# First attention: maxima of two heads turned together, first scores three heads ahead, keys in three buffers

## The chip, the cores and the metric

The kernel runs on the 8 NeuronCores of one Trainium2 chip, two cores to each of 4 batch entries. The metric is device time in microseconds of the slowest core. A core has five engines that run their own instruction streams and meet at semaphores: TensorE (PE in the rows; PEld are its weight loads), VectorE (DVE), ScalarE (ACT), GpSimd (POOL) and SyncE (SP), which here issues the DMAs.

## What is computed

The reference is a small transformer: patch and text embedding, a differential attention (`_L0_attn_ref`), a ternary-weight feed-forward part, a second attention and a second feed-forward part. The change lies in the first attention, over S = 709 tokens (1 + 196 + 512), 32 query heads of depth 16, 8 key and value heads:

```python
k = jnp.repeat(k, 2 * NQ // NKV, axis=1)
v = jnp.repeat(v, NQ // NKV, axis=1)
scores = jnp.einsum('bhqd,bhkd->bhqk', q, k) / math.sqrt(HD)
scores = jnp.where(causal, scores, -jnp.inf)
aw = jax.nn.softmax(scores, axis=-1)
...
aw = aw.reshape(Bx, NQ, 2, Sx, Sx)
aw = aw[:, :, 0] - lam * aw[:, :, 1]
attn = jnp.einsum('bhqk,bhkd->bhqd', aw, v) * (1.0 - LAMBDA_INIT)
```

## The kernel before, in words

`stage_heads` computes this attention. The 32 heads form 8 groups (g) of 4 heads (r = 0 to 3) that share one key and one value head; head n is 4g + r. Every head computes its scores twice. The **first scores** (`a_tile`, five tiles a head, query rows on the partitions, three PSUM banks psA) only serve to find each query's maximum. The **second scores** (`scores_b`, five tiles a head, key rows on the partitions, two PSUM banks psB) already have the maximum subtracted: queries and keys are stacked as bf16 parts on 96 partitions (`qT`, `kT`, in one tile `qkT`), and rows 96 and 97 of `qT` hold the negated maximum in two bf16 parts against ones in `kT`.

A head's way: TensorE writes first scores; VectorE (`maxima`) takes their masked maxima into `negm`; VectorE (`negate`) splits these into two bf16 parts in `mS`; TensorE turns `mS` with six transposes (`turn_m`, L1203) onto partitions 96 and 97 of the PSUM tile psM; ScalarE copies them into `qT` (`m_out`, L1036); TensorE computes second scores (L1244); ScalarE takes exponentials into `e` (L1063); GpSimd cuts the diagonal blocks (L1009); TensorE weights V with them (`pv`, L1261) in ten pieces during slots 1, 2 and 3 of the next group (`PIECES_AT`). ScalarE copies the sums (`o_copy`), TensorE turns them back (`turn_o`, L1209, four blocks, then two), also into psM, and VectorE divides (`o_out`, L1149 to L1155).

The order on each engine is written out by hand in `period(g)`, a loop over r. On TensorE, slot r of group g holds: first scores of head n + 2, tile by tile between second scores of head n; `turn_m` for head n + 1 behind the third step; the pieces of V's weighting for group g - 1; and behind slots 1 and 2 the turn of outputs of group g - 2. As psM is one bank, a turn of outputs waits until ScalarE has copied the maxima, and a turn of maxima until VectorE has read the outputs. Second scores wait for the exponential two tiles back, first scores for the maxima three tiles back.

GpSimd makes the bf16 parts of queries and keys of group g + 2 (`split`) into `stack`; SyncE turns `stack` by six DMA transposes (L964), one for each block of 128 tokens with all five rows (four heads and the key) in it, into `qkT[:, g % 2]`. The first group is turned by TensorE instead. SyncE waits ahead of them until all second scores of group g - 2 are done: `sp.wait_ge(s_B, 20 * (g - 1))`.

## Time and profile before

| | |
|---|---|
| timed runs | 492.76, 492.93, 519.74 us; median 492.93 |
| the profiled execution | 488.18 us; span of its slowest core 486.3 |
| spans of the 8 cores | 478.0 to 486.3 us |
| busy in the span | PE 387.1 (80%), DVE 341.0 (70%), ACT 288.1 (59%), POOL 182.0 (37%) |
| the first attention's stage | about 82 to 249 us of the span |
| costliest groups of instructions | exponentials L1063 86.1 us, maxima L1124 50.3 + 24.4, second scores L1244 56.2, first scores L1233 56.4, V's weighting L1261 50.1, reductions L1119 41.5 |

Times in rows are microseconds from the span's start of the slowest core; "idle before" is how long the engine stood still ahead of an instruction, and what ended it. Durations of matmuls are modelled, so their starts are what counts.

### The profile page before, as it was taken

What the parts mean: (1) busy time and instruction counts of PE and PEld (TensorE: products, weight loads), DVE (VectorE), ACT (ScalarE), POOL (GpSimd) and SP (SyncE); (2) the same over time, 40 slices, a digit from 0 to 9 for tenths busy, and PEclk for the clock granted to TensorE, in tenths of its full rate; (3) what the DMA queues carried; (4) which work ended last, traced back from release to release, by engine and by line L of the source; (5) the groups of instructions that cost most, each with busy time, mean ns of one, the idle gap of its engine ahead of it and who ended that gap; (6) DMA issues with size and microseconds to landing.
All of it is one profiled execution on the core that took longest, in us unless ns stands there. A gap on an engine that the chain in (4) does not pass through costs nothing. (4 is left out here: it accounts for less than half of the span.)

```text
span 486.3 us, 8995 instructions; the slowest of 8 cores (478.0 to 486.3 us)
## 1 busy us (share of the span) xinstructions
PE 387.1 (80%) x3071; PEld 242.2 (50%) x3071; DVE 341.0 (70%) x1140; ACT 288.1 (59%) x573; POOL 182.0 (37%) x312
## 2 busy tenths in 40 slices
PE   0794695979898898998866757499999999996345
PEld 0483363534343444444444424387777777764114
DVE  3657595899887977977123798866666656664794
ACT  1356583587867867867621578436554665556384
POOL 7100238648548457403340144423333533321010
PEclk9965698599999999999977799799999999999655
DMA  8991046467655215279003210100000000000000
GB/s 180 267 263 13 9 89 160 68 78 108 91 39 82 51 35 82 41 154 193 3 1 121 75 56 1 54 1 1 1 2 1 2 1 1 1 1 1 1 1 32
DMA packets 94191, 28.70 MB, mean 59 GB/s; under 512 B 82163, under 2 KB 91786, under 8 KB 94146
## 3 DMA queue, kind: packets, MB, share of 16 engines
q1 hardware_dynamic: 92874, 26.65, 27.4%
q10 hardware_dynamic: 1272, 1.48, 1.4%
q8 instruction: 24, 0.39, 0.3%
q14 instruction: 21, 0.17, 0.1%
HBM read 17.76 MB, written 3.48 MB: 44 GB/s over the span
## 5 line engine op out<-in xcount | busy, mean ns | idle before, releaser
L1063 ACT ACTIVATE heads_e<-heads_psB 128x512 f32<-128x512 f32 (+3 forms) x160 | 86.1, 560 | 30.8 <-PE heads_psB L1244 29.3
L2149 ACT ACTIVATE attn_e<-attn_masked_scores,attn_negm 128x709 f32<-128x709 f32 (+5 forms) x96 | 58.5, 611 | 50.2 <-DVE attn_negm L2197 50.2
L2197 DVE CUSTOM_DVE_ANT_0 attn_masked_scores<-attn_psS,attn_mask 128x709 f32<-128x709 f32 (+5 forms) x96 | 49.3, 559 | 23.8 <-PE attn_psS L2293 13.9
L1244 PE MATMUL heads_psB<-heads_qkT 98*128 98x197 bf16 (+2 forms) x320 | 56.2, 266 | 11.7 <-ACT heads_e L1063 9.8
L1124 DVE CUSTOM_DVE_ANT_0 heads_masked<-heads_psA,raw_mask 128x454 bf16<-128x454 f32 (+3 forms) x128 | 50.3, 424 | 16.6 <-PE heads_psA L1233 16.4
L1233 PE MATMUL heads_psA<-heads_qkT 96*128 96x454 bf16 (+6 forms) x256 | 56.4, 304 | 3.1 <-DMA heads_qkT<-raw_stack 1.1
L1261 PE MATMUL heads_psO<-heads_e,heads_v 128*32 128x197 f32 (+5 forms) x640 | 50.1, 370 | 0.9 <-POOL heads_e L1009 0.9
L1119 DVE TENSOR_REDUCE heads_mpart<-heads_psA 128x1 f32<-128x512 f32 x64 | 41.5, 651 | 3.6 <-PE heads_psA L1233 3.3
L1244 PEld LDWEIGHTS heads_psB<-heads_qkT 98*128 98x128 bf16 x320 | 26.1, 98 | 34.2 <-ACT heads_qkT L1036 17.3
L1009 POOL TENSOR_SCALAR_AFFINE_SELECT heads_e<-heads_e 128x512 f32<-128x512 f32 (+1 forms) x48 | 27.3, 607 | 35.2 <-ACT heads_e L1063 35.2
L1233 PEld LDWEIGHTS heads_psA<-heads_qkT 96*128 96x128 bf16 (+1 forms) x256 | 19.9, 103 | 32.3 <-DVE heads_mpart L1119 13.1
L1942 POOL TENSOR_TENSOR attn_q_rest<-raw_raw,attn_q_upper 128x710 fp32r<-128x710 f32 x7 | 11.8, 1691 | 39.0 <-DVE attn_q_upper L1937 39.0
L1036 ACT ACTIVATE heads_qkT<-heads_psM 2x710 bf16<-2x710 bf16 x32 | 24.2, 755 | 2.8 <-PE heads_psM L1203 1.9
L1124 DVE CUSTOM_DVE_ANT_0 heads_masked<-heads_psA,raw_mask,heads_mpart 128x128 bf16<-128x128 f32 x64 | 24.4, 381 | 0.0
L1261 PEld LDWEIGHTS heads_psO<-heads_e,heads_v 128*32 128x32 f32 x640 | 16.9, 108 | 14.3 <-issue 11.1
L2329 PE MATMUL attn_psP<-all_wv,raw_raw 128*128 128x128 f32 x192 | 23.5, 279 | 0.0
L2329 PEld LDWEIGHTS attn_psP<-all_wv,raw_raw 128*128 128x128 f32 x192 | 22.1, 192 | 2.5 <-ACT raw_raw L2157 2.2
L2293 PE MATMUL attn_psS<-raw_raw 64*128 64x454 f32 (+3 forms) x128 | 20.3, 413 | 1.7 <-DVE attn_negm L2197 1.7
L995 POOL TENSOR_TENSOR all_att<-heads_w 128x128 f32<-128x128 f32 (+1 forms) x16 | 6.2, 388 | 38.6 <-DVE heads_w L1155 38.6
L2341 PE MATMUL attn_psO<-attn_e,attn_vp 128*64 128x355 f32 (+5 forms) x168 | 18.7, 342 | 0.0
L2149 ACT ACTIVATION_READ_ACCUMULATOR attn_e<-attn_masked_scores,attn_negm 128x1 f32 (+1 forms) x96 | 17.9, 187 | 0.0
L223 POOL TENSOR_TENSOR raw_stack<-raw_raw,raw_zero 128x480 bf16<-128x480 f32 x8 | 8.7, 1092 | 19.2 <-DMA raw_raw<-v_scratch 15.3
(414 smaller groups left out, 927.4 us busy)
## 6 DMA issues: line engine op xcount, KB each, us to landing
front_w<-in_L_ffn_w SPq DMA_DIRECT2D x2, 1024.0 KB, 15.7
q_scratch<-qkv_o SPq DMA_DIRECT2D x6, 256.0 KB, 2.1
raw_raw<-q_scratch SPq DMA_DIRECT2D x32, 48.0 KB, 2.7
front_w<-in_L_ffn_w_gate SPq DMA_DIRECT2D x1, 1024.0 KB, 15.0
front_w<-in_L_ffn_w_up SPq DMA_DIRECT2D x1, 1024.0 KB, 17.4
front_w<-in_L_ffn_w_down SPq DMA_DIRECT2D x1, 1024.0 KB, 16.5
all_wq<-in_L_attn_Wq SPq DMA_DIRECT2D x2, 512.0 KB, 8.4
all_wk<-in_L_attn_Wk SPq DMA_DIRECT2D x2, 512.0 KB, 7.5
```

Of the source, the lines that this page charges most:

```text
L1009: pool.affine_select(out=block, in_=block, compare_op=ALU.is_ge, fill=0.0, base=0, pattern=[[0, QH], [1, min(P, cols)]], channel_multiplie ...
L1036: act.activation(qT[96:98, n // QH % 2, n % QH, 0:T + 1], psMb[96:98, 0:T + 1], ACT.Copy).then_inc(s_mT, 1)
L1063: act.activation(e[:, s, r, B_AT[u]:B_AT[u] + B_COLS[u]], psB[:, (r + u) % 2, 0:B_COLS[u]], ACT.Exp, scale=HD ** -0.5).then_inc(s_exp, 1)
L1119: last = dve.tensor_reduce(far, scores, AX.X, ALU.max, negate=True)
L1124: last = dve.tensor_tensor_reduce(masked[0:rows, M_AT[i]:M_AT[i] + cols], scores, mask[0:rows, end - cols:end], -1.0, far if k0 else 3e38, ...
L1233: last = pe.matmul(psA[0:rows, bank, at:at + cols], qT[0:96, s, r, Q_AT[i]:Q_AT[i] + rows], kT[0:96, s, k0:k0 + cols], start=True, stop=True)
L1244: last = pe.matmul(psB[:, (r + u) % 2, at:at + cols], kT[0:ST, s, j * P:(j + 1) * P], qT[0:ST, s, r, q0:q0 + cols], start=True, stop=True)
L1261: last = pe.matmul(psO[32 * r:32 * r + 32, bank, c0:c0 + cols], v[:, s, j, :], e[:, s, r, at:at + cols], start=(j == 0), stop=final)
L2149: act.activation(e[0:rows, s, hh, E_AT[j]:E_AT[j] + w], masked[0:rows, u % 4, 0:w], ACT.Exp, bias=negm[0:rows, s, u:u + 1], scale=-1.0, ac ...
L2197: dve.tensor_tensor_reduce(masked[0:rows, u % 4, 0:w], psS[0:rows, b0:b0 + w], mask[0:rows, K_AT[j]:K_AT[j] + w], -1.0, 3e38, ALU.add, ALU ...
L2293: last = pe.matmul(psS[0:rows, at[hh]:at[hh] + 2 * Q_OWN[j]], kk[dims[hh], s, keys], q[dims[hh], s, :].rearrange("p (two n) -> p two n", t ...
L2329: last = pe.matmul(psP[:, t * P:(t + 1) * P], xT[:, c, t * P:(t + 1) * P], w_pair(wv, c, m), start=(c == 0), stop=(c == DC - 1))
```

## The change

1. From head 8 on (`SOLO`), the maxima of two heads are split by one pair of VectorE instructions and turned by one set of six transposes, of 34 columns: one head comes out on partitions 64 and 65 of psM, the other on 96 and 97. `negm` gets four buffers, `mS` columns of 64, which are zeroed once by VectorE.
2. In slots of heads 2 to 6 TensorE issues six tiles of first scores, so that from head 7 on these run three heads ahead.
3. `kT` becomes a tile of its own with three buffers, `qT` keeps two.
4. `stack` is laid out row by row; a group is turned by five DMA transposes (keys, then each head) of six blocks each, each head's with waits of its own.
5. Outputs are turned behind slots 0 and 2 in place of 1 and 2; in even slots ScalarE copies maxima behind the first exponential.

```diff
+SOLO = 8
+LATE = (2, 7)
+def a_issued(n):
+    return AU * (n + 2) + min(max(n - LATE[0], 0), LATE[1] - LATE[0])
+def m_count(n):
+    return n + 1 if n < SOLO else SOLO + (n - SOLO) // 2 + 1
...
-        self.stack = k.sb(ctx, "stack", [P, 2, NT, 5, P], BF16)
+        self.stack = k.sb(ctx, "stack", [P, 2, 5, NT, P], BF16)
...
-        qkT = sb("qkT", [P, 2, QH + 1, TP], BF16)
-        mpart, negm = sb("mpart", [P, 2, 2]), sb("negm", [P, 2, NT])
-        mS = sb("mS", [P, 2, NT, 2], BF16)
+        qT, kT = sb("qT", [P, 2, QH, TP], BF16), sb("kT", [P, 3, TP], BF16)
+        mpart, negm = sb("mpart", [P, 2, 2]), sb("negm", [P, 4, NT])
+        mS = sb("mS", [P, 2, NT, 64], BF16)
...
                     if g >= 2:
-                        sp.wait_ge(s_B, 20 * (g - 1))
-                    for c in range(NT):
-                        sp.dma_start_transpose(out=qkT[:, s, :, c * P:(c + 1) * P],
-                                               in_=stack[:, s, c, :, :].rearrange("p r n -> p (r n)")).then_inc(s_turned[s], 16)
+                        sp.wait_ge(s_kturned, 16 * (g - 1))
+                    if g >= 3:
+                        sp.wait_ge(s_B, 20 * (g - 2))
+                    sp.dma_start_transpose(out=kT[:, g % 3, :].rearrange("p (c n) -> p c n", n=P),
+                                           in_=stack[:, s, QH, :, :].rearrange("p c n -> p (c n)")).then_inc(s_kturned, 16)
+                    for r in range(QH):
+                        if g >= 2:
+                            sp.wait_ge(s_qturned[r], 16 * (g - 1))
+                            sp.wait_ge(s_B, 20 * (g - 2) + 5 * (r + 1))
+                        sp.dma_start_transpose(out=qT[:, s, r, :].rearrange("p (c n) -> p c n", n=P),
+                                               in_=stack[:, s, r, :, :].rearrange("p c n -> p (c n)")).then_inc(s_qturned[r], 16)
...
-                            if u == M_STEP - 1 and (n + 1 < 4 * NG):
+                            if u == M_STEP - 1 and (n + 1 < SOLO or n % 2) and n + 1 < 4 * NG:
+                                m_out(n + 1)
+                            if u == 0 and n >= SOLO and n % 2 == 0:
                                 m_out(n + 1)
...
+                dve.memset(mS[:, :, :, :], 0.0).then_inc(s_initv, 1)
...
+                        if 0 < n <= SOLO:
+                            negate(n - 1, n - 1, u)
+                        elif n > SOLO and n % 2 == 0:
+                            negate(n - 2, n - 1, u)
...
-                        if r in (1, 2) and (g >= 2):
-                            o_out(g - 2, s, r - 1)
+                        for m in range(a_issued(n) // AU, a_issued(n + 1) // AU):
+                            maxima_and_parts(m)
+                        if r in (0, 2) and (g >= 2):
+                            o_out(g - 2, s, r // 2)
...
+                    out, col = (psMb[64:98, :], 0) if n >= SOLO else (psMb[96:98, :], 32 * (n % 2))
+                    width = 34 if n >= SOLO else 2
...
-                            if u == 2 and has_m and has_o and r in (2, 3):
-                                pe.wait_ge(s_on, 2 * (g - 2) + r - 1)
+                            if u == M_STEP and has_m and has_o:
+                                pe.wait_ge(s_on, 2 * (g - 2) + (r + 1) // 2)
...
-                        if r in (1, 2) and has_o:
+                        if r in (0, 2) and has_o:
+                            pe.wait_ge(s_mT, min(n + 2, 4 * NG))
...
+                            pe.wait_ge(s_oT, 2 * (g - 2) + r // 2 + 1)
+                            turn_o(g - 2, r // 2)
```

How this moves instructions is seen at three places. First TensorE at the end of slot 0 and the start of slot 1 of a middle group, before (psA are first scores, psB second ones, psO the weighting of V):

```order
L1244 MATMUL heads_psB<-heads_qkT 128x197 x2
L1244 MATMUL heads_psB<-heads_qkT 128x69
L1244 MATMUL heads_psB<-heads_qkT 128x197 x2
L1233 MATMUL heads_psA<-heads_qkT 128x512
L1233 MATMUL heads_psA<-heads_qkT 128x454
L1244 MATMUL heads_psB<-heads_qkT 128x512
L1261 MATMUL heads_psO<-heads_e,heads_v 32x512 x4
```

And the same place of the change:

```order
L1284 MATMUL heads_psB<-heads_qT,heads_kT 128x197 x2
L1284 MATMUL heads_psB<-heads_qT,heads_kT 128x69
L1284 MATMUL heads_psB<-heads_qT,heads_kT 128x197 x2
L1245 MATMUL heads_psM<-all_identf,heads_oT 128x128 x4
L1273 MATMUL heads_psA<-heads_kT,heads_qT 128x512
L1273 MATMUL heads_psA<-heads_kT,heads_qT 128x454
L1284 MATMUL heads_psB<-heads_qT,heads_kT 128x512
L1301 MATMUL heads_psO<-heads_e,heads_v 32x512 x4
```

The four-block turn of outputs now stands here; before, it stood at the end of slot 1.

ScalarE in slot 0 of a middle group before (512, 512, 453, 463 and 394 are a head's five exponentials, 2x710 the copy of maxima, psO the copies of outputs):

```order
L1063 ACTIVATE heads_e<-heads_psB 128x512 x2
L1043 ACTIVATE heads_oT<-heads_psO 128x512
L1063 ACTIVATE heads_e<-heads_psB 128x453
L1036 ACTIVATE heads_qkT<-heads_psM 2x710
L1063 ACTIVATE heads_e<-heads_psB 128x463
L1043 ACTIVATE heads_oT<-heads_psO 128x197
L1063 ACTIVATE heads_e<-heads_psB 128x394
```

And in the change:

```order
L1085 ACTIVATE heads_e<-heads_psB 128x512
L1058 ACTIVATE heads_qT<-heads_psM 2x710
L1085 ACTIVATE heads_e<-heads_psB 128x512
L1065 ACTIVATE heads_oT<-heads_psO 128x512
L1085 ACTIVATE heads_e<-heads_psB 128x453
L1085 ACTIVATE heads_e<-heads_psB 128x463
L1065 ACTIVATE heads_oT<-heads_psO 128x197
L1085 ACTIVATE heads_e<-heads_psB 128x394
```

The copy of maxima stands behind the first exponential in place of the third. Slot 2 is changed in the same way, slots 1 and 3 are not.

VectorE in the change at the end of a slot 0 and the start of the slot 1 behind it:

```order
L1150 ISA heads_masked,heads_negm<-heads_psA,raw_mask,heads_mpart 128x197
L1150 ISA heads_negm 128x1
L1191 RECIPROCAL heads_rc<-heads_psM 128x16
L1193 TENSOR_TENSOR heads_rc<-heads_rc,heads_coef 128x16
L1197 TENSOR_TENSOR heads_w<-heads_psM,heads_rc 128x256
L1145 TENSOR_REDUCE heads_mpart<-heads_psA 128x1
L1163 CAST heads_mS<-heads_negm 128x12
L1145 TENSOR_REDUCE heads_mpart<-heads_psA 128x1
L1166 TENSOR_TENSOR heads_mS<-heads_negm,heads_mS 128x12
```

The division of four blocks (L1191 to L1197) comes a slot earlier than before, and the two conversions take twelve elements, in every second slot.

## Rows read from the trace of the kernel before

**Rows 1.** Stretches: us, then busy time (instructions) of PE, PEld, DVE, ACT, POOL; granted clock, DMA share, GB/s

```profile
149.00:167.00 18.00, 16.55 (x175) 7.77 (x174) 15.26 (x69) 13.60 (x26) 10.85 (x20) 1.00 0.32 50
```

**Rows 2.** Waits from 85 to 250 us: engine, line, what for, us in total, times, longest

```profile
ACT heads_e L1063 <- PE heads_psB L1244: 29.3, 66, 1.6
PEld heads_psB L1244 <- ACT heads_qkT L1036: 17.3, 18, 1.1
...
PE heads_psA L1233 <- DMA heads_qkT<-raw_stack: 1.1, 2, 0.9
```

**Rows 3.** Timeline of PE in group 4: start, duration, instruction, count, idle before

```profile
150.79 0.38 PE L1244 MATMUL heads_psB<-heads_qkT 98*128 98x512 bf16 x1 [0.70 <-ACT heads_e L1063]
...
155.63 0.34 PE L1244 MATMUL heads_psB<-heads_qkT 98*128 98x197 bf16 x2
155.81 0.60 PE L1209 MATMUL heads_psM<-all_identf,heads_oT 128*128 128x128 f32 x4
156.25 0.57 PE L1233 MATMUL heads_psA<-heads_qkT 96*128 96x512 bf16 x2
156.66 0.38 PE L1244 MATMUL heads_psB<-heads_qkT 98*128 98x512 bf16 x1
...
157.44 0.37 PE L1233 MATMUL heads_psA<-heads_qkT 96*128 96x454 bf16 x1
...
158.43 0.37 PE L1233 MATMUL heads_psA<-heads_qkT 96*128 96x326 bf16 x2
...
159.70 0.38 PE L1233 MATMUL heads_psA<-heads_qkT 96*128 96x198 bf16 x3
...
161.10 0.38 PE L1244 MATMUL heads_psB<-heads_qkT 98*128 98x512 bf16 x1
...
165.53 0.38 PE L1244 MATMUL heads_psB<-heads_qkT 98*128 98x512 bf16 x1 [0.48 <-ACT heads_e L1063]
```

**Rows 4.** Timeline of ACT from one group's first exponential to the next one's

```profile
147.27 1.08 ACT L1063 ACTIVATE heads_e<-heads_psB 128x512 f32<-128x512 f32 x2 [0.23 <-PE heads_psB L1244]
148.24 0.60 ACT L1043 ACTIVATE heads_oT<-heads_psO 128x512 f32<-128x512 f32 x1
148.72 0.57 ACT L1063 ACTIVATE heads_e<-heads_psB 128x453 f32<-128x453 f32 x1
149.31 0.76 ACT L1036 ACTIVATE heads_qkT<-heads_psM 2x710 bf16<-2x710 bf16 x1
150.09 0.56 ACT L1063 ACTIVATE heads_e<-heads_psB 128x463 f32<-128x463 f32 x1
...
161.52 0.60 ACT L1063 ACTIVATE heads_e<-heads_psB 128x512 f32<-128x512 f32 x1 [0.18 <-PE heads_psB L1244]
...
166.01 1.08 ACT L1063 ACTIVATE heads_e<-heads_psB 128x512 f32<-128x512 f32 x2 [0.23 <-PE heads_psB L1244]
```

**Rows 5.** Timeline of DVE at the end of slot 2 and in slot 3

```profile
160.90 0.20 DVE L1149 RECIPROCAL heads_rc<-heads_psM 128x8 f32<-128x8 f32 x1
...
161.54 0.68 DVE L1119 TENSOR_REDUCE heads_mpart<-heads_psA 128x1 f32<-128x512 f32 x1
162.14 0.17 DVE L1135 CAST heads_mS<-heads_negm 128x6 bf16<-128x6 f32 x1
162.21 0.62 DVE L1119 TENSOR_REDUCE heads_mpart<-heads_psA 128x1 f32<-128x454 f32 x1
```

**Rows 6.** Timeline of DVE in group 0: the first reductions of two heads that follow

```profile
105.61 0.68 DVE L1119 TENSOR_REDUCE heads_mpart<-heads_psA 128x1 f32<-128x512 f32 x1
...
108.91 0.68 DVE L1119 TENSOR_REDUCE heads_mpart<-heads_psA 128x1 f32<-128x512 f32 x1
```

**Rows 7.** Timeline of ACT: the first exponential of head 10

```profile
138.34 0.60 ACT L1063 ACTIVATE heads_e<-heads_psB 128x512 f32<-128x512 f32 x1 [1.60 <-PE heads_psB L1244]
```

**Rows 8.** Timeline of ACT: the first exponentials of heads 30 and 31

```profile
231.63 0.60 ACT L1063 ACTIVATE heads_e<-heads_psB 128x512 f32<-128x512 f32 x1 [0.16 <-PE heads_psB L1244]
...
235.74 0.60 ACT L1063 ACTIVATE heads_e<-heads_psB 128x512 f32<-128x512 f32 x1 [0.17 <-PE heads_psB L1244]
```

More of the change, by code:

```diff
@@ L209, in constants @@
         pool.wait_ge(self.s_init, 2)
-        pool.memset(self.stack[:, :, :, 4, 96:98], 1.0).then_inc(self.s_init, 1)
+        pool.memset(self.stack[:, :, 4, :, 96:98], 1.0).then_inc(self.s_init, 1)
         pool.wait_ge(self.s_init, 3)
@@ L942, in stage_heads @@
         s_vc = sem("v_copied")
-        s_turned = [sem(f"stack_turned{s}") for s in range(2)]
-        turns = lambda g: 16 * NT * ((g + 1) // 2)
+        s_kturned, s_qturned = sem("stack_k_turned"), [sem(f"stack_q_turned{r}") for r in range(QH)]
         s_K, s_kT, s_Q, s_qT, s_M, s_mT = sem("k_turned"), sem("kT_ready"), sem("q_turned"), sem("qT_ready"), sem("m_turned"), sem("mT_ready")
@@ L1017, in period @@
                         if g:
-                            pool.wait_ge(s_turned[s], turns(g))
+                            pool.wait_ge(s_kturned, 16 * g)
+                            for r in range(QH):
+                                pool.wait_ge(s_qturned[r], 16 * g)
                         else:
@@ L1107, in lambda_factors, with maxima @@
                     dve.wait_ge(s_coef, 2)
-                def maxima(n, s, between):
+                def maxima(n, between):
+                    s = n % 2
                     if n == 0:
@@ L1158, in _ @@
                 k_out()
-                maxima(0, 0, lambda u: None)
-                maxima(1, 1, lambda u: negate(0, 0, u))
+                maxima_and_parts(0)
+                maxima_and_parts(1)
                 def period(g):
@@ L1165, in period @@
                         n = 4 * g + r
-                        def between(u):
-                            if n + 1 < 4 * NG:
-                                negate(n + 1, (r + 1) % 2, u)
-                        if n + 2 < 4 * NG:
-                            maxima(n + 2, r % 2, between)
-                        elif n + 1 < 4 * NG:
-                            for u in range(5):
-                                between(u)
-                        if r in (1, 2) and (g >= 2):
-                            o_out(g - 2, s, r - 1)
+                        for m in range(a_issued(n) // AU, a_issued(n + 1) // AU):
+                            maxima_and_parts(m)
+                        if r in (0, 2) and (g >= 2):
+                            o_out(g - 2, s, r // 2)
                         if n == 1:
@@ L1190, in turn_k @@
                     for c in range(NT):
-                        last = pe.transpose(psQ[0:ST, c * P:(c + 1) * P], stack[:, 0, c, 4, 0:ST], k.ident[:, :])
+                        last = pe.transpose(psQ[0:ST, c * P:(c + 1) * P], stack[:, 0, QH, c, 0:ST], k.ident[:, :])
                     last.then_inc(s_K, 1)
@@ L1195, in turn_q, with turn_m @@
                     for c in range(NT):
[L1196 removed]
+                        last = pe.transpose(psQ[0:96, c * P:(c + 1) * P], stack[:, 0, r, c, 0:96], k.ident[:, :])
                     last.then_inc(s_Q, 1)
[L1199 to L1200 removed]
+                def turn_m(n):
+                    pe.wait_ge(s_mS, m_count(n))
+                    out, col = (psMb[64:98, :], 0) if n >= SOLO else (psMb[96:98, :], 32 * (n % 2))
+                    width = 34 if n >= SOLO else 2
                     for c in range(NT):
                         rows = Q_ROWS[c]
[L1203 removed]
+                        last = pe.transpose(out[:, Q_AT[c]:Q_AT[c] + rows], mS[0:rows, n // 2 % 2, c, col:col + width], k.ident[0:rows, 0:rows])
                     last.then_inc(s_M, 1)
@@ L1225, in a_tile @@
                             pe.wait_ge(s_qT, n + 1)
-                        elif r == 0:
-                            pe.wait_ge(s_turned[s], turns(n // QH))
+                        else:
+                            pe.wait_ge(s_qturned[r], 16 * g)
+                        if n >= QH and r == 0:
+                            pe.wait_ge(s_kturned, 16 * g)
                     bank = (AU * n + u) % 3
@@ L1232, in a_tile @@
                         rows = Q_ROWS[i]
-                        last = pe.matmul(psA[0:rows, bank, at:at + cols], qT[0:96, s, r, Q_AT[i]:Q_AT[i] + rows], kT[0:96, s, k0:k0 + cols],
+                        last = pe.matmul(psA[0:rows, bank, at:at + cols], qT[0:96, s, r, Q_AT[i]:Q_AT[i] + rows], kT[0:96, g % 3, k0:k0 + cols],
                                          start=True, stop=True)
@@ L1243, in scores_b @@
                     for j, q0, cols, at in B_TILES[u]:
-                        last = pe.matmul(psB[:, (r + u) % 2, at:at + cols], kT[0:ST, s, j * P:(j + 1) * P], qT[0:ST, s, r, q0:q0 + cols],
+                        last = pe.matmul(psB[:, (r + u) % 2, at:at + cols], kT[0:ST, n // QH % 3, j * P:(j + 1) * P], qT[0:ST, s, r, q0:q0 + cols],
                                          start=True, stop=True)
```

69 lines of the change are left out of this document (36 added, 33 removed).

## The prediction, as it was made before the changed kernel ran

> **What bounds the kernel now.** The change touches only the first attention, so I read the table of stretches first, then the waits of that stage, and then three engines in order of time through one group of four heads. The table [rows 1] shows the stage's middle: in 18 us VectorE is busy 15.26, TensorE 16.55 (its ends are modelled) and ScalarE 13.60, at full granted clock. No engine is full, and the waits [rows 2] go round in a circle: ScalarE waits for second scores (29.3 us), TensorE for ScalarE's copies of the maxima (17.3), and VectorE idles 2.7 of the 18 us. Where such a ring has only two PSUM buffers for second scores and three for first ones, the price of a step is its place in the ring.
>
> The ring repeats exactly: ScalarE's first exponential of a group stands at 147.27 and at 166.01 [rows 4], 18.74 us a group. I cut a group at each head's first second-score matmul, the 98x512 rows of L1244 [rows 3], and call these pieces slots 0 to 3 (r in the code): the marks are 146.79 (165.53 less 18.74), 150.79, 156.66, 161.10 and 165.53, so the slots last 4.00, 5.87, 4.44 and 4.43 us. Slot 1 is TensorE's: it holds most of the weighting with V and the turn of four output blocks, and VectorE idles in it. Slot 0 is ScalarE's, with two output copies beside exponentials and one maxima copy. Slots 2 and 3 are a mixed chain: second scores, 512-exponential and so on until the exponential of 453, then the maxima copy of 0.76, and only then the next exponential, whose end lets TensorE go on: 149.31 to 150.09 is 0.78 [rows 4], and 150.09 to TensorE's 150.79 is 0.70.
>
> **The change, part by part.**
>
> Slot 0 (head 8, 12, ... in the work). It loses its six transposes of maxima and gains the turn of four output blocks, which stood behind slot 1. ScalarE's maxima copy moves from behind the third exponential to behind the first. The rows give the new chain from TensorE's mark: the exponential starts 0.48 later (165.53 to 166.01); the copy can start when it has ended, 0.60 plus 0.02 (a copy of maxima starts 0.59 behind an exponential of 0.57, 148.72 to 149.31); then 0.78; the second exponential 0.49; the output copy 0.48 (148.24 to 148.72); the third exponential 0.57 to its end; 0.11 to TensorE's last second scores (they need it, as there are two buffers); 0.18 to the output turn and 0.44 for it (155.63, 155.81, 156.25); 0.41 until the next mark (156.25 to 156.66). Sum 4.56, so slot 0 gets 0.56 longer. VectorE's division of the outputs, queued in front of the next maxima, waits for that turn: I get some 1.5 us of idle VectorE here, covered by slot 1, where TensorE is what takes long. If that cover fails, it is the second rival.
>
> Slot 1 loses the output turn (0.44) and keeps the rest: 5.43. Its other chain (exponential of 453, maxima copy, next exponential) would give 5.30, so TensorE still sets it. Slots 0 and 1 together: 9.99 against 9.87.
>
> Slot 2 loses six transposes. From the mark to the last first-score step is 159.70 less 156.66, 3.04; the step with transposes takes 1.27 (158.43 to 159.70), the same step without 0.99 (157.44 to 158.43), so 2.76 remain. Then 0.21 to second scores, 0.42 to the exponential (161.10 to 161.52), 0.70 to the next mark, since no maxima copy stands between: 4.09 in place of 4.44. VectorE's own work there is 3.15 for a head's maxima (3.30 [rows 6] less 0.15 for the conversions, below) and 0.64 for the division (160.90 to 161.54 [rows 5]), 3.79, just hidden.
>
> Slot 3 keeps transposes and the copy behind the third exponential: 4.43 as before. A turn of 34 columns in place of 2 moves as many rows through TensorE; I cost it at nothing. A group is then 4.56 + 5.43 + 4.09 + 4.43 = 18.51, a gain of 0.23. Groups 2 to 6 give 5 x 0.23 = 1.15.
>
> VectorE's conversions. Four pairs a group become two, twelve elements wide. The casts last 0.17, but the next reduction starts 0.07 behind the cast's start (162.14, 162.21) [rows 5]: some 0.15 a head, 0.3 a group, up to 1 us if the whole durations counted. No slot is VectorE's in my chain, so its worth is nothing in the sum. The Trainium skill ("VectorE: DVE Perf Modes", The DRAIN you can't avoid) says that the next operation does not start until the pipe has emptied; by that each removed pair would be worth its full durations, and the row speaks against it, as the reduction starts before the cast ends. The skill ("Perfetto Trace Analysis", Optimizing Scalar/DVE Operations) also says that where these engines are not saturated but cause bubbles elsewhere, breaking instructions up may let work finish sooner; joining two heads is the opposite, and here it is bought with the longer lead.
>
> The lead of three heads. Heads 2 to 6 issue six first-score tiles each in place of five. In group 0 VectorE is full: a head's maxima take 3.30 (105.61 to 108.91) [rows 6] and TensorE waits for its banks. Three of the extra tiles fall there: 3 x 3.30/5 = 2.0; the other two fall under TensorE's slots of group 1, 0.2 each. About 0.3 goes into a wait that is there anyway. So second scores start 2.1 us later by head 8 (bounds 1.0 and the whole head, 3.3). It comes back only at the end: head 29 has no first scores beside it. Slot 0 of group 7 loses the two tiles behind the turn (4.17, so 0.17 over before); slot 1 falls to its exponential chain, 4.90 against 5.46 (5.87 less the 0.41 of next tiles, which that slot lacks already); slot 2 (head 30) took 4.11 (231.63 to 235.74) [rows 8] with a copy in the chain, and 3.55 without. Together a gain of 0.96. Behind the last exponential, group 6's first output turn now comes ahead of the weighting and under GpSimd's masks: 0.3.
>
> Transposes by DMA. Now five of six blocks in place of six of five; the same bytes. The queue of SyncE used to wait until all second scores of the group two back had ended, two slots ahead of the first scores that need the result. Now keys wait for no group that is still at work, and each row of queries only for its own head two groups back, four slots ahead of its use with the longer lead. Where this was late before, the wait goes: ScalarE idled 1.60 in front of 138.34 [rows 7], in slot 1 of group 2, and TensorE waited 1.1 us for the transposes [rows 2]; I take a gain of 1.0 (bounds 0 and 1.6). The price of one new transpose is unknown; with two slots more to run in, I cost it at nothing and leave 2 us for it in the range. Keys in three buffers cost nothing by themselves. The new memset of 768 elements stands ahead of the keys' copy: nothing at least, about 1 us at most (a reduction over 512 takes 0.68 [rows 5]); I take 0.3.
>
> Sum: 0.3 + 2.1 - 1.0 - 1.15 - 0.96 - 0.3 = -1.0. Everything behind the stage waits for it, so the span goes from 486.3 to 485.3, and the profiled run from 488.18 to 487.1. The three timed runs have their median at 492.93, 1% above the profiled one; against it I forecast 491.9.
>
> **The rivals.**
> 1. Faster by some us: slot 0 doesn't get longer. If the early maxima copy overlaps the first exponential, or TensorE gets the output turn in before its last second scores matter, slot 0 stays at 4.00 and a group falls to 17.95. Six groups by 0.56 more: 3.4, which with the -1.0 makes -4.4: 488.5 (from 492.93). For it: ScalarE's sum of work in slot 0 is unchanged. Against: TensorE's order puts the turn behind second scores that need the third exponential.
> 2. Slower, the other side: slot 1 doesn't get shorter. VectorE starts it 2 us later than now, its joined conversion is wider, and TensorE, instead of being free of the turn, waits for banks. Slot 1 stays at 5.87, six groups lose 0.44: +2.6, total +1.6: 494.5. It decides when slots 0 and 1 together exceed about 10.2 us. For it: the ring has hardly any slack. Against: VectorE needs 3.15 us and a conversion in a slot of 5.43, so it can catch up.
> 3. VectorE is the true bound, and with fewer conversions and a longer lead the others fall in behind it: 15.26 of 18 is 15.9 of 18.74, less 0.3 for the conversions 15.6 a group; 3.1 less in six groups is 18.8: 474. For it: in slots 2 and 3 VectorE hardly idles. Against: it idles in slot 1, where TensorE's work alone is longer than its own.
> 4. The DMA transposes are dearer or block each other row by row, and first scores stall in groups 1 to 3: 2 us and more, 493.9 upwards.
>
> **How the numbers follow.** Forecast 0.53, rival 1 0.18, rival 2 0.19, rival 3 0.03, rival 4 0.07. The range must reach rivals 1, 2 and 4 and the step from the profiled run to the timed ones: 487.0 to 496.0. A measurement of this kernel tells about 2% from no change, 9.9 us; only rival 3 and a rare piling up of others reach that: faster 0.04, within 0.92, slower 0.04.
>
> **What would show it.** Right: the marks of a group in the middle stand 4.5 to 4.6, 5.4, 4.1 and 4.4 apart, 18.5 in all; VectorE idles over 1 us ahead of its division in slot 0; head 8's first exponential is about 2 us later than before; no DMA is named as a releaser behind head 4. Wrong: a period under 18.2 (rival 1 or 3) or over 18.75 (rival 2), slot 1 as long as before, or a wait of first scores for a transpose.

## The result and the profile after

The changed kernel takes 496.94 us (median of four runs, 495.13 to 498.36); the kernel before, run beside it on the same chip, 492.85. The ratio is 1.0101, with a 95% interval from 1.0063 to 1.0139: slower by 1%, on the other side of no change than the forecast of 491.9, and outside its range (487.0 to 496.0). A second measurement on another chip gave 1.0128 (1.0085 to 1.0172). On the chips of the experiments, pairs of cores were at times disturbed, that is, held at a lower granted clock for a long stretch (0.81 for 125 us on two cores of one run), with the kernel before as well, so the ratios are of runs without that, and the traces are read on undisturbed cores. What I read there is the time from the first to the last start of an exponential ("the stage") and the time from one group's first exponential to the next one's ("a group").

| | before | after |
|---|---|---|
| median of runs, us | 492.85 | 496.94 |
| profiled run, us | 488.18 | 496.12 |
| span of its slowest core, us | 486.3 | 494.4 |
| stage, first to last exponential, slowest core, us | 144.2 | 151.7 |
| the same on all eight cores, us | 143.7 to 144.7 | 151.7 to 153.5 |

The head of the page after: span; busy times; in slices of a fortieth of the span the busy tenths of TensorE and the clock that it was granted.

```profile
span 494.4 us, 8869 instructions; the slowest of 8 cores (487.5 to 494.4 us)
PE 392.0 (79%) x2999; PEld 240.2 (49%) x2999; DVE 340.6 (69%) x1117; ACT 288.0 (58%) x573; POOL 181.0 (37%) x312
PE   0791996979898898898965778399999999997345
PEclk9985797799898989988977779989999999999755
```

TensorE has 72 instructions fewer than before (2999 against 3071: twelve pairs of heads, six transposes saved in each) and is busy longer, 392.0 us against 387.1. Of the 8.1 us that the span of the slowest core is longer, 7.5 are in the stage. ScalarE's exponentials (start, duration, engine, line, tiles) stand on the slowest core as follows, the first one of the stage, then the first ones of groups 2 to 7, then the last three in one row (the last of them starts at 243.03).

```profile
91.31 1.08 ACT L1085 ACTIVATE heads_e<-heads_psB 128x512 f32<-128x512 f32 x2
...
127.54 0.60 ACT L1085 ACTIVATE heads_e<-heads_psB 128x512 f32<-128x512 f32 x1 [0.23 <-PE heads_psB L1284]
...
147.65 0.60 ACT L1085 ACTIVATE heads_e<-heads_psB 128x512 f32<-128x512 f32 x1 [0.23 <-PE heads_psB L1284]
...
167.68 0.60 ACT L1085 ACTIVATE heads_e<-heads_psB 128x512 f32<-128x512 f32 x1 [0.23 <-PE heads_psB L1284]
...
187.79 0.60 ACT L1085 ACTIVATE heads_e<-heads_psB 128x512 f32<-128x512 f32 x1 [0.23 <-PE heads_psB L1284]
...
206.31 0.60 ACT L1085 ACTIVATE heads_e<-heads_psB 128x512 f32<-128x512 f32 x1 [0.23 <-PE heads_psB L1284]
...
226.45 0.60 ACT L1085 ACTIVATE heads_e<-heads_psB 128x512 f32<-128x512 f32 x1 [0.23 <-PE heads_psB L1284]
...
242.01 1.51 ACT L1085 ACTIVATE heads_e<-heads_psB 128x453 f32<-128x453 f32 x3 [0.17 <-PE heads_psB L1284]
```

The groups take 20.11, 20.03, 20.11, 18.52 and 20.14 us, where they took 18.74 [rows 4]. (That row's group, called group 4 there, is number 3 if the first is 0, as I count here; nothing hangs on it.) One of the five is what I had forecast, the others are 1.5 to 1.6 us longer. The table of stretches over the same groups says what sets them apart; its columns are those of [rows 1], where 18 us had TensorE busy 16.55 at a granted clock of 1.00.

```profile
147.70:167.70 20.00, 18.16 (x172) 8.10 (x170) 15.77 (x67) 14.30 (x27) 11.55 (x22) 0.91 0.34 51
167.70:187.80 20.10, 18.25 (x172) 8.10 (x171) 15.70 (x67) 14.34 (x27) 11.58 (x22) 0.92 0.34 51
187.80:206.30 18.50, 16.66 (x172) 7.97 (x171) 15.64 (x67) 14.33 (x26) 11.57 (x22) 1.00 0.37 55
```

The same 172 matmul instructions take TensorE 1.6 us longer where the granted clock is 0.92; VectorE and ScalarE do the same work in all three. In steps of 1 us the clock in the group from 167.68 looks like this:

```profile
168.00:169.00 1.00, 0.77 (x8) 0.38 (x5) 1.00 (x4) 0.98 (x2) 1.00 (x3) 1.00 0.88 159
169.00:170.00 1.00, 0.26 (x3) 0.20 (x3) 1.00 (x9) 0.97 (x3) 1.00 (x3) 1.00 0.07 8
170.00:171.00 1.00, 0.45 (x6) 0.34 (x5) 0.16 (x2) 1.00 (x4) 1.00 (x3) 1.00 0.00 0
171.00:172.00 1.00, 1.00 (x8) 0.47 (x5) 0.48 (x2) 0.68 (x3) 1.00 (x2) 1.00 0.00 0
172.00:173.00 1.00, 1.00 (x9) 0.16 (x8) 0.97 (x3) 0.60 (x1) 0.92 (x2) 0.58 0.00 0
173.00:174.00 1.00, 1.00 (x6) 0.13 (x2) 1.00 (x4) 0.00 (x0) 0.92 (x2) 0.50 0.00 0
174.00:175.00 1.00, 1.00 (x7) 0.36 (x9) 1.00 (x3) 0.19 (x1) 0.92 (x2) 0.50 0.00 0
175.00:176.00 1.00, 1.00 (x9) 0.11 (x2) 0.03 (x2) 0.41 (x1) 0.92 (x2) 0.72 0.00 0
```

For 2 us at the end of slot 0 TensorE is busy 0.26 and 0.45; then slot 1 begins, TensorE is full, and its clock is at 0.50 (1.2 in place of 2.4 GHz) for much of it. Slot 1 is TensorE's own, so the loss stands in the open. In the kernel before, the thinnest part of the same slot reads 0.75 and 0.47, and the clock stays at 1.00:

```profile
168.00:169.00 1.00, 0.75 (x4) 0.29 (x4) 0.96 (x7) 0.95 (x3) 1.00 (x3) 1.00 0.63 128
169.00:170.00 1.00, 0.47 (x5) 0.26 (x9) 1.00 (x3) 1.00 (x4) 1.00 (x3) 1.00 0.50 100
```

The timeline of TensorE in the changed kernel (a group's second scores at the end of slot 0, the next mark, and the weighting with V that follows) names what it waited for; the last two rows are the mark and the weighting of the group at full clock.

```profile
169.74 0.38 PE L1284 MATMUL heads_psB<-heads_qT,heads_kT 98*128 98x197 bf16 x3 [0.83 <-ACT heads_e L1085]
170.67 0.34 PE L1284 MATMUL heads_psB<-heads_qT,heads_kT 98*128 98x197 bf16 x2 [0.55 <-ACT heads_e L1085]
...
171.70 0.38 PE L1284 MATMUL heads_psB<-heads_qT,heads_kT 98*128 98x512 bf16 x1
172.01 1.85 PE L1301 MATMUL heads_psO<-heads_e,heads_v 128*32 128x512 f32 x8
...
191.80 0.38 PE L1284 MATMUL heads_psB<-heads_qT,heads_kT 98*128 98x512 bf16 x1
192.11 1.06 PE L1301 MATMUL heads_psO<-heads_e,heads_v 128*32 128x512 f32 x8
```

The same weighting takes 1.85 us and 1.06. On all eight cores 28 of the 40 groups from 2 to 6 last 20.0 us or more (two of them 21.5) and the rest 18.52; before, the clock fell in none. The Trainium skill ("TensorE: Matmul & The Clock Gate", A second HAM failure mode: psum-queue depth-cycling) tells of a kernel that went to and fro between the two rates because TensorE idled briefly between groups of matmuls. The trace is in line with it, as the two idle pieces here are 0.83 and 0.55 us, but the group that kept its clock has the same ones, 0.83 and 0.56.

### The profile page after: what moved, and what is told of

Same layout as the page of the kernel before. It is cut to its first block and busy times, and to the rows that moved or that the text cites. A ratio compares the mean times of both kernels' runs of the same rounds, so it can differ in the third digit from the quotient of the medians.

```text
span 494.4 us, 8869 instructions; the slowest of 8 cores (487.5 to 494.4 us)
## 1 busy us (share of the span) xinstructions
PE 392.0 (79%) x2999; PEld 240.2 (49%) x2999; DVE 340.6 (69%) x1117; ACT 288.0 (58%) x573; POOL 181.0 (37%) x312
## 5 line engine op out<-in xcount | busy, mean ns | idle before, releaser
L1085 ACT ACTIVATE heads_e<-heads_psB 128x512 f32<-128x512 f32 (+3 forms) x160 | 86.5, 562 | 38.1 <-PE heads_psB L1284 36.2
L1284 PE MATMUL heads_psB<-heads_qT,heads_kT 98*128 98x197 bf16 (+2 forms) x320 | 58.7, 272 | 12.4 <-ACT heads_e L1085 11.2
L1273 PE MATMUL heads_psA<-heads_kT,heads_qT 96*128 96x454 bf16 (+6 forms) x256 | 58.6, 310 | 5.0 <-DVE heads_mpart L1145 2.8
L1301 PE MATMUL heads_psO<-heads_e,heads_v 128*32 128x197 f32 (+5 forms) x640 | 51.7, 404 | 0.0
L1284 PEld LDWEIGHTS heads_psB<-heads_qT,heads_kT 98*128 98x128 bf16 x320 | 26.4, 99 | 36.7 <-ACT heads_e L1085 16.9
L1273 PEld LDWEIGHTS heads_psA<-heads_kT,heads_qT 96*128 96x128 bf16 (+1 forms) x256 | 20.7, 103 | 37.8 <-DVE heads_mpart L1145 15.9
L1058 ACT ACTIVATE heads_qT<-heads_psM 2x710 bf16<-2x710 bf16 x32 | 24.1, 753 | 2.8 <-PE heads_psM L1239 1.9
L1301 PEld LDWEIGHTS heads_psO<-heads_e,heads_v 128*32 128x32 f32 x640 | 14.0, 111 | 18.1 <-issue 14.9
L1191 DVE RECIPROCAL heads_rc<-heads_psM 128x16 f32<-128x16 f32 (+1 forms) x16 | 3.7, 230 | 25.3 <-PE heads_psM L1245 25.3
```

What stands on the lines that cost most here:

```text
L1058: act.activation(qT[96:98, n // QH % 2, n % QH, 0:T + 1], psMb[at:at + 2, 0:T + 1], ACT.Copy).then_inc(s_mT, 1)
L1085: act.activation(e[:, s, r, B_AT[u]:B_AT[u] + B_COLS[u]], psB[:, (r + u) % 2, 0:B_COLS[u]], ACT.Exp, scale=HD ** -0.5).then_inc(s_exp, 1)
L1273: last = pe.matmul(psA[0:rows, bank, at:at + cols], qT[0:96, s, r, Q_AT[i]:Q_AT[i] + rows], kT[0:96, g % 3, k0:k0 + cols], start=True, sto ...
L1284: last = pe.matmul(psB[:, (r + u) % 2, at:at + cols], kT[0:ST, n // QH % 3, j * P:(j + 1) * P], qT[0:ST, s, r, q0:q0 + cols], start=True, ...
L1301: last = pe.matmul(psO[32 * r:32 * r + 32, bank, c0:c0 + cols], v[:, s, j, :], e[:, s, r, at:at + cols], start=(j == 0), stop=final)
```

## The experiments

Theory A: the arithmetic of slots holds at full clock, and the time is lost because slot 0 lost TensorE work and became thin, whereupon the clock falls in slot 1. Theory B: the longer lead, the DMA transposes or the new waits cost it. Theory C: pairing makes VectorE late in slot 1 (the prediction's rival 2).

### Work for TensorE in the thin stretch

Two fills at the end of slot 0 (count 2, then 3), and the last first-score tile three times.

```diff
+    for _ in range(count):
+        pe.matmul(psM[:, 384:512], k.identf[:, :], k.identf[:, :], start=True, stop=True)
...
+    again = 3 if u == AU - 1 and n >= 11 and n % QH == 3 else 1
-    for i, k0, cols, at in A_TILES[u]:
+    for i, k0, cols, at in again * A_TILES[u]:
```

> The changed kernel, with TensorE given extra work in the thin stretch of slot 0 from group 2 on: the last first-score tile of that slot is issued three times instead of once (the same values written twice more), and five 128x128 fp32 matmuls write into a part of the maxima's PSUM bank that nothing reads. Nothing of the output comes from the extra work. Theory A (the thin stretch, in which TensorE waits for ScalarE some 1.4 us, makes the granted clock fall to 0.50 to 0.58 in slot 1): the granted clock stays at 1.00 in all of groups 2 to 7, the groups take 18.5 to 18.8 us each instead of 20.1, slot 1's 128x512 value matmuls take about 1.06 us instead of 1.85, and the run is some 7 us shorter than the changed kernel, 488 to 490 us. Theory B (the longer lead of the first scores, the DMA transposes row by row or the new waits cost the time, the clock being a by-product): the groups stay at 20.1 us or more, since this edit only adds work: 497 to 500 us. Theory C (pairing makes VectorE late in slot 1, and TensorE waits for banks): as B, 497 us or more.

Measured: on the six undisturbed cores every group from 2 to 6 takes 18.54 or 18.55 us, and the stage 145.6 in place of 151.7 to 153.5. One group, then its slot 0, of core 0:

```profile
144.70:163.20 18.50, 18.04 (x187) 9.61 (x186) 15.60 (x67) 14.31 (x27) 11.58 (x22) 1.00 0.30 55
163.20:167.20 4.00, 3.86 (x38) 3.20 (x35) 2.69 (x14) 3.86 (x8) 4.00 (x8) 1.00 0.26 53
```

Added work made the stage 6 us shorter, which B and C exclude. The expected time of the run, 488 to 490 us, could not be seen (lowest 502.63, with four cores disturbed). A variant filled only with transposes, eleven of them, and no repeated tile:

```diff
-        pe.matmul(psM[:, 384:512], k.identf[:, :], k.identf[:, :], start=True, stop=True)
+        pe.transpose(psM[:, 384:512], k.identf[:, :], k.identf[:, :])
```

> The changed kernel with eleven 128x128 fp32 transposes on TensorE at the two places of slot 0 at which the earlier kernel with extra work had five fp32 matmuls, into PSUM that nothing reads, and no first-score tile repeated. Theory A in the form that any work of TensorE in the thin stretch keeps the clock: 1.00 and groups at 18.5 to 18.8 us on undisturbed cores, as with the matmuls. If transposes don't count as work for the clock: it falls to half in most groups as in the changed kernel, groups at 20.1 us or more. Theory B: 20.1 us or more whatever the fill.

Measured: 18.52 or 18.53 us in all 40 groups, stage 143.9 us on five cores and 145.4 or 145.5 on three, where the clock fell once in group 1, ahead of all fills. Core 4, one group and slot 0:

```profile
144.70:163.20 18.50, 17.84 (x182) 9.12 (x182) 15.58 (x68) 14.34 (x26) 11.58 (x22) 1.00 0.32 55
163.20:167.20 4.00, 3.66 (x33) 2.79 (x32) 2.67 (x15) 3.85 (x8) 4.00 (x8) 1.00 0.29 53
```

Transposes held the clock as matmuls did: with nothing but transposes added to the changed kernel it stayed at 1.00, where it had fallen in 28 of 40 groups. The Trainium skill ("TensorE: Matmul & The Clock Gate", Part 4: PE-mode transpose) says that transposes do not count as TensorE being busy in the same way and that the full rate does not engage for them; the measurement differs, and it decides.

The stage is still no shorter than before (143.7 to 144.7): with the clock cured, the change gains nothing.

### Pairing undone, and the output turns

```diff
-SOLO = 8
+SOLO = 32
```

> The changed kernel with the pairing undone: every head's maxima are turned and copied in its own slot as before, the first scores still three heads ahead, keys in three buffers, DMA transposes row by row, outputs turned behind slots 0 and 2 as changed. Theory A: TensorE keeps its six transposes per slot, the stretch in slot 0 is less thin, but the output's copy still stands ahead of the third exponential there; the clock is at 1.00 in most groups, groups take 18.6 to 19.0 us, 488 to 492 us. Theory B (lead, DMA transposes): the time stays near the changed kernel's, 495 to 499 us. Theory C (pairing's VectorE lateness): 488 to 493 us as in A, but with groups of the changed kernel that run at full clock not faster than these.

Measured: all 40 groups at 18.50 us, the clock full; stage 144.2 to 144.9 us on the cores where it never fell, 145.7 or 145.8 where it fell in group 1. The expected time of the run was not reached (498.85: four cores were disturbed behind this stage), that of a group was bettered. One slot 0 on core 2:

```profile
162.60:166.60 4.00, 3.29 (x28) 1.82 (x26) 3.03 (x16) 3.92 (x8) 4.00 (x8) 1.00 0.26 52
```

So a group without pairing is as short as one with it at full clock (18.52). The 0.23 us that I had worked out does not come from pairing. With the output turns put back behind slots 1 and 2 too:

```diff
-                        if r in (0, 2) and (g >= 2):
-                            o_out(g - 2, s, r // 2)
+                        if r in (1, 2) and (g >= 2):
+                            o_out(g - 2, s, r - 1)
```

(and the same in TensorE's order and waits.)

> Only the lead of three heads and the DMA transposes row by row with keys in three buffers are left of the change; maxima are turned for each head alone and outputs are turned behind slots 1 and 2, both as before. Theory A: the clock is at 1.00 from group 2 on, as before, groups take 18.7 us, head 8's first exponential is some 2 to 3 us later and the stall of head 12's keys is gone: 491 to 495 us. Theory B: 495 to 499 us, groups at 20 us. Theory C: as A.

Measured: 18.73 or 18.74 in all 40 groups from 2 to 6, run 491.79 to 493.35 in three of four. That the clock would stay at 1.00 from group 2 on was not borne out in full: in group 7 it fell on three of eight cores. Slots by first exponentials, in us, medians (where the clock falls early, part of the loss shows already at the end of slot 0):

| | slot 0 | 1 | 2 | 3 | group |
|---|---|---|---|---|---|
| before | 3.94 | 5.87 | 4.44 | 4.48 | 18.74 |
| lead and DMA rows only | 3.94 | 5.87 | 4.44 | 4.49 | 18.73 |
| pairing undone | 4.17 | 5.40 | 4.44 | 4.49 | 18.50 |
| changed, full clock | 4.43 | 5.55 | 4.06 | 4.48 | 18.52 |
| changed, clock falls | 5.13 | 6.45 | 4.05 | 4.48 | 20.11 |

Moving the outputs gives all of the gain: 0.47 off slot 1 for 0.23 on slot 0. Pairing, with the early copy that belongs to it, takes 0.38 off slot 2 and gives it back in slot 0 (0.26, the copy that now stands ahead of the second exponential) and slot 1 (0.15). The 0.15 are TensorE's own. Up to the transposes of slot 1 both kernels are level; the next first scores start 0.84 us behind the first transpose with 2 columns (pairing undone, core 2), and 0.99 with 34 (changed, core 6):

```profile
169.49 0.31 PE L1239 MATMUL heads_psM<-all_ident,heads_mS 70*2 70x70 bf16 x3
...
170.33 0.38 PE L1273 MATMUL heads_psA<-heads_kT,heads_qT 96*128 96x198 bf16 x3
```

```profile
194.90 0.49 PE L1239 MATMUL heads_psM<-all_ident,heads_mS 70*34 70x70 bf16 x6
...
195.89 0.37 PE L1273 MATMUL heads_psA<-heads_kT,heads_qT 96*128 96x198 bf16 x3
```

In between stands a piece of V's weighting: with 2 columns its first matmuls start behind the third transpose (169.59), with 34 none starts before the six are through (195.32). Neither row names a wait for VectorE.

The lead is the other cost. Head 8's first exponential comes 36.2 us after the first on the cores where the clock did not fall ahead of it, against 33.4 before: heads 0 to 5 last 4.16, 3.61, 4.45, 3.91, 5.56 and 5.62 us where they lasted 4.13, 3.61, 4.23, 3.53, 3.52 and 5.40. Of 2.9 us, 2.0 fall on head 4. On six of eight cores the clock fell in group 1 besides, and head 8 came at 37.8 us or later. So the lead costs clock too, without any pairing: in group 1 TensorE is busy 0.10 and 0.34 in two microseconds that follow each other (core 3; before, the thinnest two are 0.41 and 0.92), and in group 7 it is busy 2.62 of the first 4 us (before: 3.03). With a lead of two heads no fall began in either group on an undisturbed core.

### DMA rows and third buffer alone

```diff
-LATE = (2, 7)
+LATE = (2, 2)
```

> Only the DMA transposes row by row and the third buffer of keys are left of the change; maxima alone, first scores two heads ahead, outputs behind slots 1 and 2, all as before. Theory A: head 8's first exponential 33.4 us after the first as before, groups at 18.73 us, the late keys of head 12 gone (group 2 at 18.73 instead of 19.4 to 19.8): first to last exponential 143.0 us. Theory B: head 8 at 36 to 38 us, 146 us or more.

(On top of the edit before: the lead is two heads again.) Measured on the four undisturbed cores: head 8 at 33.4 us, groups 18.73 to 18.82 with none longer at group 2, stage 143.2 to 143.4. As expected by A.

### ScalarE's order in slot 0

```diff
-    if u == M_STEP - 1 and (n + 1 < SOLO or n % 2) and n + 1 < 4 * NG:
-        m_out(n + 1)
-    if u == 0 and n >= SOLO and n % 2 == 0:
+    if u == M_STEP - 1 and n + 1 < 4 * NG:
         m_out(n + 1)
```

> The changed kernel with one move: ScalarE copies the maxima of the even slot's next head back behind its third exponential (where the odd slots have it) instead of behind its first. The two copies no longer stand together ahead of the third exponential of slot 0. Theory A: TensorE's wait for ScalarE in slot 0 (0.83 and 0.55 us in the changed kernel) shrinks by about the copy's 0.6 us and the stretch is less thin; the clock falls in fewer groups, and the run takes 488 to 494 us, if the rest of the wait still makes it fall then 495 to 497 us with the drop at another place. Theories B and C: 496 to 498 us, with the clock falling as in the changed kernel.

Measured: on the six undisturbed cores the clock falls in 9 of 30 groups, on two of them in none; a group at full clock takes 18.75 us (slots 4.17, 5.64, 4.44, 4.48). So the missing transposes alone give slot 2 nothing, its gain needs the early copy, and the 0.26 of slot 0 go with that copy as well. The run took 493.06 to 497.20 us in three of four, which spans both ranges of A. Core 6:

```profile
169.00:173.00 4.00, 2.87 (x22) 1.57 (x20) 2.90 (x15) 3.94 (x8) 4.00 (x8) 1.00 0.38 69
```

Then the other copies, with the maxima's left early:

```diff
-    if r == 0 and u in (1, 3) and g >= 2:
-        o_copy(g - 2, u // 2)
+    if r == 0 and u in (2, 4) and g >= 2:
+        o_copy(g - 2, u // 2 - 1)
```

> The changed kernel with ScalarE's two output copies of slot 0 moved from behind the second and fourth to behind the third and fifth exponential, so that of the two copies ahead of the third exponential only the maxima's is left; pairing and all else as changed. Theory A (TensorE's wait in slot 0 behind the stacked copies makes the clock fall): the gaps of 0.83 and 0.55 us on TensorE there shrink to 0.6 us in sum or less, the clock falls in at most half as many groups as in the changed kernel (22 of 40 on its cores from group 2 to 6), and groups with a full clock take 18.4 to 18.8 us. If the missing transposes alone made it fall, whatever TensorE waits for: it falls in as many groups as in the changed kernel.

(The 22 of 40 in it is a miscount: it is 28 of 40.) Measured: the clock falls in 24 of 40 groups; at full clock a group takes 18.45 or 18.46 us. TensorE's gaps, in the timeline of core 1, and its slot 0:

```profile
169.07 0.79 PE L1284 MATMUL heads_psB<-heads_qT,heads_kT 98*128 98x197 bf16 x5 [0.83 <-ACT heads_e L1085]
170.09 0.63 PE L1245 MATMUL heads_psM<-all_identf,heads_oT 128*128 128x128 f32 x4 [0.23 <-ACT heads_oT L1065]
```

```profile
167.00:171.00 4.00, 2.73 (x21) 1.58 (x20) 2.73 (x14) 3.94 (x8) 4.00 (x8) 0.99 0.29 53
```

My expectation failed: the gaps went from 1.38 to 1.06 us, not to 0.6, since the first of them ends with the second exponential, which the maxima's copy delays and no output copy does. The clock still fell in more than half of the groups, so the stack of two copies is not what makes it fall: ScalarE is full in slot 0 in all of these orders (3.92 to 3.94 of 4.00 us), TensorE waits for it there, and pairing took away transposes that TensorE did meanwhile. With the copy at one and the same place, behind the third exponential, the clock falls in 9 of 30 groups with pairing and in 0 of 40 without. Side by side, TensorE's busy time in the 4 us from a group's first exponential, and in how many undisturbed groups of 2 to 6 the clock fell:

| kernel | TensorE busy, us of 4 | clock fell |
|---|---|---|
| changed | 2.48 | 28 of 40 |
| output copies later | 2.73 | 24 of 40 |
| maxima's copy later | 2.87 | 9 of 30 |
| before | 3.03 | 0 of 40 |
| lead and DMA rows only | 3.03 | 0 of 40 |
| pairing undone | 3.29 | 0 of 40 |
| filled, transposes | 3.66 | 0 of 40 |
| filled, matmuls | 3.86 | 0 of 30 |

The two ends of the table, in rows of the stretches: before, core 1, then changed, core 6.

```profile
166.00:170.00 4.00, 3.03 (x28) 1.55 (x30) 3.94 (x17) 3.94 (x9) 4.00 (x8) 1.00 0.69 133
```

```profile
187.80:191.80 4.00, 2.48 (x22) 1.57 (x20) 2.67 (x14) 3.93 (x8) 4.00 (x8) 1.00 0.25 49
```

The second is of the group in which the clock did not fall, and it has the same 2.48 us as the group at 167.70 in which it did. Why one falls and its neighbour doesn't, with the same work at the same places, these runs don't settle.

### What is left that helps

The lead two heads long, no pairing, outputs behind slots 0 and 2, DMA rows and third buffer kept:

> The kernel with every head's maxima turned alone in its own slot (pairing undone), the first scores two heads ahead as before, but the outputs turned behind slots 0 and 2, the DMA transposes row by row and the keys in three buffers. Theory A (what is left of the gain is the place of the output turns, 18.50 us a group without pairing; the lead of three costs 2.8 us by head 8, more where the clock falls there): head 8's first exponential 33.4 us after the first, every group from 2 on at 18.50 us with the clock at 1.00, and from first to last exponential 141.5 to 142.5 us on undisturbed cores against 143.8 before and 151.7 with the change: some 2 us faster than before. Theory B (row-by-row transposes cost the time): head 8's first exponential stays at 36 to 38 us and the stage at 144 us or more.

Measured: 485.67 to 487.36 us in the three undisturbed of six runs (the kernel before had one such beside it, 489.79); head 8 at 33.4 us; no clock fall in groups 2 to 7; stage 142.2 or 142.3 us on five cores, 143.0 on two, and 145.9 on the eighth, whose clock was down from group 0 into group 1. Groups 2 to 5 take 18.58, not 18.50. Last, the kernel before with the output turns moved and nothing else:

```diff
-                        if r in (1, 2) and (g >= 2):
-                            o_out(g - 2, s, r - 1)
+                        if r in (0, 2) and (g >= 2):
+                            o_out(g - 2, s, r // 2)
```

> The kernel before with one move: the outputs of the two groups earlier are turned behind slots 0 and 2 instead of 1 and 2 (with VectorE's divisions). Theory A: groups 3 to 6 at 18.50 us instead of 18.74 with the clock at 1.00, head 8 at 33.4 us, the late keys of head 12 still there (group 2 at 19.1 to 19.6): first to last exponential 142.5 to 143 us. If the 18.50 needs the row-by-row transposes or the longer lead instead: groups stay at 18.74 us, 143.8 us.

> The kernel before with its output turns behind slots 0 and 2, once more, now timed against the kernel before. In the first look its undisturbed cores took 141.9 to 142.7 us from first to last exponential. If the 18.50 us a group are what sets it: groups 3 to 6 at 18.50 us, 141.9 us of stage against 143.8, and 490 to 491 us or less against 492.8 where neither is disturbed (ratio 0.995 to 0.997).

Measured: in the first look groups at 18.50 us and a stage of 141.9 to 142.7 on four undisturbed cores; then, on another chip, 487.12 us (median of 12 runs) against 490.31 before (17 runs), ratio 0.9956, interval 0.9918 to 0.9995, stage 141.9 to 143.1. That is a gain of 0.4%, with an interval that only just lies below no change, from one move. The version ahead of it has no interval, as it had a single undisturbed run of the kernel before beside it; the two can't be ranked by their runs. Its exponentials of group 4, slot 0 and the first of group 5, on core 4:

```profile
158.93 1.08 ACT L1063 ACTIVATE heads_e<-heads_psB 128x512 f32<-128x512 f32 x2 [0.23 <-PE heads_psB L1244]
159.90 0.60 ACT L1043 ACTIVATE heads_oT<-heads_psO 128x512 f32<-128x512 f32 x1
160.38 0.57 ACT L1063 ACTIVATE heads_e<-heads_psB 128x453 f32<-128x453 f32 x1
160.97 0.76 ACT L1036 ACTIVATE heads_qkT<-heads_psM 2x710 bf16<-2x710 bf16 x1
...
177.43 1.09 ACT L1063 ACTIVATE heads_e<-heads_psB 128x512 f32<-128x512 f32 x2 [0.23 <-PE heads_psB L1244]
```

Group 2 takes 18.50 here as well, on all eight cores, against 19.3 to 19.8 before: with the outputs moved the late keys are gone without any DMA edit. Beside it ran the changed kernel:

> The changed kernel itself on the chip of these runs: 151 to 154 us from first to last exponential on undisturbed cores, groups of 20.1 us where the clock falls in slot 1 and 18.52 us where it does not, 495 to 498 us where no pair of cores is disturbed.

Measured: 496.31 us, ratio 1.0128; stage 149.8 to 153.6 (151 to 154 was expected); 27 of 40 groups with a fallen clock, the others at 18.52.

## Why the prediction was wrong, step by step

**The step that failed** is one that it never priced: it took every row at full granted clock ("at full granted clock" stands in its first paragraph as a finding on the kernel before) and left it there for the kernel after. Slot 2's "loses six transposes" and slot 0's "loses its six transposes" were costed as pure gain or as nothing, "some 1.5 us of idle VectorE here, covered by slot 1" was looked at for VectorE only, and nobody asked what TensorE does meanwhile. It idles 1.38 us in two pieces in ScalarE's slot, and slot 1, which was to be the cover, runs at half rate: +1.6 us and at times 3.0 in 28 of 40 groups. On the slowest core that is four of five groups, 6.3 us, and 1.5 more in group 7, which lasts 16.58 us (226.45 to 243.03) against 15.06 at full clock.

**Slots.** Forecast 4.56, 5.43, 4.09, 4.43, sum 18.51. In the one full-clock group of the slowest core TensorE's marks stand at 187.31, 191.80, 197.35, 201.41 and 205.83: 4.49, 5.55, 4.06, 4.42, sum 18.52. At full clock the sum came out, though not each of its terms. "A turn of 34 columns ... I cost it at nothing" is off by 0.15: slot 1 is 5.55 with pairing and 5.40 without. Slot 2 was said to shorten because it loses six transposes and the copy; without the early copy it stays at 4.44, transposes gone or not. Rivals 1 (slot 0 not longer) and 3 (VectorE the bound) fell, and so did rival 2: slot 1 didn't stay at 5.87, and its 0.15 are not VectorE's. What the chain did not say either is which edit earned the 0.23: the outputs' move alone gives 18.50, and pairing as much as nothing (18.52).

**VectorE's idle piece in slot 0.** It was to be over 1 us ahead of the division; the row after:

```profile
171.49 0.26 DVE L1191 RECIPROCAL heads_rc<-heads_psM 128x16 f32<-128x16 f32 x1 [1.33 <-PE heads_psM L1245]
...
173.20 0.22 DVE L1163 CAST heads_mS<-heads_negm 128x12 bf16<-128x12 f32 x1
173.31 0.62 DVE L1145 TENSOR_REDUCE heads_mpart<-heads_psA 128x1 f32<-128x454 f32 x1
```

1.33 us, as forecast, and the reduction again starts inside the cast (0.11 behind its start, [rows 5]: 0.07).

**The lead.** Forecast +2.1 by head 8, measured +2.9 where the clock held, +4.4 where it fell in group 1. I had put most of it, 2.0, into group 0; 2.0 of the 2.9 us stand on head 4 alone (3.52 to 5.56 us), the first of group 1. Ahead of the second scores that end it, TensorE's order has two tiles of first scores. On core 6 these wait 0.97 and 0.67 us for VectorE's reductions, and ScalarE stands still for 1.64. VectorE was still the one waited for, one group later than I had it. No run isolates this.

**The late keys of head 12.** Forecast -1.0 from the DMA rows. The stall is gone in every kernel of the set that has them (19.3 to 19.8 before, 18.73 with them alone, stage 143.2), so the size was right: 0.6 to 1.1. It is no merit of the rows only, since the outputs' move alone removes it too. As forecast, no wait for a transpose by DMA is left in the stage behind head 4.

**Rival 4** (DMA transposes dear): fell, except that with a lead of two and the outputs moved groups take 18.58 with them and 18.50 without.

**Group 7.** Forecast -0.96. By first exponentials it had 3.94, 5.46, 4.11 and 2.58 us to the last one, and 4.02, 4.87, 3.58, 2.59 on a core that held its clock: -1.03. The 0.3 behind it and the 0.3 of the memset can't be told from the spread of the cores (the rest of the run after the last exponential lasts 246 to 251 us either way).

Sum by these sizes for a core whose clock never falls: +2.9 for the lead, -1.0 for group 2 (19.52, the median of the cores before, to 18.52; late keys and slots together), -0.9 for groups 3 to 6, -1.0 for group 7: 0.0 for the stage. The kernel filled with transposes agrees, 143.9 us against 143.7 to 144.7 before. The profiled run was forecast at 487.1 and took 496.12: of these 9.0 us, 7.8 are the clock's on the slowest core and 0.8 are what the lead was mis-sized by (2.9 against 2.1); the last 0.4 lie outside the stage, and no run tells where.

## What to carry to other kernels

When a change takes work from TensorE in a stretch where it waits for another engine, read TensorE's busy time in steps of 1 us around that stretch as well as the chain: the work that comes next may run at 1.2 GHz, and what was removed (six transposes of 2 columns) may have been what kept it at 2.4. Cut a combined change into its moves before trusting a sum: here one of the moves carried the whole gain, one was worth nothing and cost the clock, and one cost 3 us and now and then the clock too. And price a longer lead at the place where the pipeline fills, tile by tile, since it comes back only at the end.

## What the chip showed that I had not expected

- The clock falls without TensorE ever idling for a whole microsecond: its two gaps are 0.83 and 0.55 us, and it does some work in every microsecond of the stretch (0.26 and 0.45 busy). It returns to 1.00 within slot 1 (0.72 in the microsecond from 175), under full work.
- Eleven 128x128 fp32 transposes on TensorE hold the clock in 40 of 40 groups, as matmuls do in 30 of 30 (18.52 and 18.54 us a group).
- A group with exactly the same busy time (2.48 of 4 us) may or may not lose the clock: 28 and 27 of 40 in two runs of the changed kernel.
